# Layer-norm statistics of a graph kernel spread over 25 edge groups, and the node features loaded earlier in the queue

## The edit

The statistics are taken two tiles behind a group's copy instead of five, over 25 groups (2 to 26) instead of ten (0 to 9). The load of X is issued behind the second edge load instead of behind the fourth. VectorE takes the root and the Newton step after its round 6 instead of round 2, just ahead of the first node round. The number of activations for the sums and squares is the same; there are 25 small ones for the means instead of ten. The scratch for the values nobody reads is two tiles instead of five.

```diff
@@ -191,7 +191,7 @@
         h2 = pair_tiles(spare, 2 * PAIR * D)
         update = pair_tiles(spare, 3 * PAIR * D)
         softp = pair_tiles(spare, 4 * PAIR * D)
-        unused = spare[0:NT, 3 * PAIR * D:(3 * PAIR + CT) * D].rearrange("p (t d) -> p t d", d=D)
+        unused = pair_tiles(spare, 3 * PAIR * D)
         spare3 = work[:, J * P + 4 * J * W:]
         out_sumT = spare3[:, 0:2 * PN].rearrange("p (s n) -> p s n", n=PN)
         h_in = spare3[0:NT, 2 * PN:2 * PN + PAIR * D].rearrange("p (t d) -> p t d", d=D)
@@ -401,7 +401,8 @@
 
             for g in range(RING):
                 load_edges(group_edges(g), g, 0)
-            sp.dma_start(X[:, :, :], x_t).then_inc(x_loaded, 16)
+                if g == 1:
+                    sp.dma_start(X[:, :, :], x_t).then_inc(x_loaded, 16)
             with sp.Fori(1, G // RING - 1) as k:
                 for i in range(RING):
                     load_edges(group_edges(k * RING + i), i, k * RING + (i - RING + 1))
@@ -911,45 +912,43 @@
                 act.activation(window_sums[:, slot, :], pB[:, slot, 0:P], ACT.Copy).then_inc(sums_copied, 1)
 
 
-            def tile_sums(c):
-
-                wait_if(act, squares_ready, c * CT)
+            def pair_sums(q):
+
+                wait_if(act, squares_ready, q * PAIR)
                 act.wait_ge(x_loaded, 16)
                 act.sem_inc(sums_turn, 1)
-                for t in range(CT):
-                    act.activation(unused[:, t, :], X[:, bass.ds(c * CT + t, 1), :].squeeze(1), ACT.Copy,
-                                   accum_out=sum1[:, bass.ds(c * CT + t, 1)]).then_inc(tile_sums_ready, 1)
-
-            def tile_squares(c):
-                act.wait_ge(tile_sums_ready, (c + 1) * CT)
+                for t in range(PAIR):
+                    act.activation(unused[:, t, :], X[:, bass.ds(q * PAIR + t, 1), :].squeeze(1), ACT.Copy,
+                                   accum_out=sum1[:, bass.ds(q * PAIR + t, 1)]).then_inc(tile_sums_ready, 1)
+
+            def pair_squares(q):
+                act.wait_ge(tile_sums_ready, (q + 1) * PAIR)
                 act.sem_inc(sums_turn, 1)
-                act.activation(negmean1[:, bass.ds(c * CT, CT)], sum1[:, bass.ds(c * CT, CT)], ACT.Copy,
+                act.activation(negmean1[:, bass.ds(q * PAIR, PAIR)], sum1[:, bass.ds(q * PAIR, PAIR)], ACT.Copy,
                                scale=-1.0 / D).then_inc(mean1_ready, 1)
-                act.wait_ge(mean1_ready, c + 1)
+                act.wait_ge(mean1_ready, q + 1)
                 act.sem_inc(sums_turn, 1)
-                for t in range(CT):
-                    act.activation(unused[:, t, :], X[:, bass.ds(c * CT + t, 1), :].squeeze(1), ACT.Square,
-                                   bias=negmean1[:, bass.ds(c * CT + t, 1)],
-                                   accum_out=squares1[:, bass.ds(c * CT + t, 1)]).then_inc(squares_ready, 1)
-
-            def stats_pair(first_chunk):
-                for i in range(2):
-                    copy_sums1(i, first_chunk + i, 2)
-                    tile_sums(first_chunk + i)
-                    tile_squares(first_chunk + i)
-
-            stats_pair(0)
+                for t in range(PAIR):
+                    act.activation(unused[:, t, :], X[:, bass.ds(q * PAIR + t, 1), :].squeeze(1), ACT.Square,
+                                   bias=negmean1[:, bass.ds(q * PAIR + t, 1)],
+                                   accum_out=squares1[:, bass.ds(q * PAIR + t, 1)]).then_inc(squares_ready, 1)
+
+            def stats_step(slot, g, q):
+                copy_sums1(slot, g, 2)
+                pair_sums(q)
+                pair_squares(q)
+
+            for g in range(STATS_GROUP):
+                copy_sums1(g % 2, g, 2)
             act.wait_ge(lone_offsets_made, 1)
             act.dma_start(lone_table, lone_offsets).then_inc(lone_offsets_stored, 16)
-            with act.Fori(1, CHUNKS // 2) as k:
-                stats_pair(k * 2)
-            for g in range(CHUNKS, STATS_DONE * RING):
+            stats_step(0, STATS_GROUP, 0)
+            with act.Fori(0, PAIRS // 2) as h:
+                stats_step(1, h * 2 + (STATS_GROUP + 1), h * 2 + 1)
+                stats_step(0, h * 2 + (STATS_GROUP + 2), h * 2 + 2)
+            for g in range(STATS_GROUP + PAIRS, NODE_START * RING):
                 copy_sums1(g % 2, g, 2)
             root(var1, rstd1, 1)
-
-            def copy_round(k):
-                for i in range(RING):
-                    copy_sums1(i % 2, k * RING + i, 2)
 
             def make_h1(n, p):
                 wait_if(act, h1_turned, n)
@@ -1025,8 +1024,6 @@
                 if lag >= 2:
                     copy_h2T(p - 2)
 
-            with act.Fori(STATS_DONE, NODE_START) as k:
-                copy_round(k)
             act.wait_ge(weight_copied, 7)
             act.wait_ge(half_made, 1)
             make_h1(0, 0)
@@ -1329,16 +1326,14 @@
             edge_round(0, first=True)
             dve.wait_ge(lone_nodes_loaded, 32)
             dve.tensor_scalar(lone_offsets, lone_nodes, 4.0 * D, None, ALU.mult).then_inc(lone_offsets_made, 1)
-            with dve.Fori(1, STATS_DONE) as k:
+            with dve.Fori(1, NODE_START) as k:
                 edge_round(k)
 
             dve.wait_ge(squares_ready, TILES)
             dve.tensor_scalar(var1[:, :], squares1[:, :], 1.0 / D, LN_EPS, ALU.mult, ALU.add).then_inc(var_ready, 1)
             newton_root(var1[:, :], rstd1[:, :], newton1[:, :], 1)
-            dve.wait_ge(mean1_ready, CHUNKS)
+            dve.wait_ge(mean1_ready, PAIRS)
             dve.tensor_tensor(shift1[:, :], negmean1[:, :], rstd1[:, :], ALU.mult).then_inc(stats_ready, 1)
-            with dve.Fori(STATS_DONE, NODE_START) as k:
-                edge_round(k)
             for p in range(3):
                 edge_round(p + NODE_START, p=p, lag=p)
             with dve.Fori(NODE_START + 3, ROUNDS) as k:
```

More of the change, by code:

```diff
@@ L43 @@
 PAIR = 2
-STATS_DONE = 3
+STATS_GROUP = 2
 NODE_START = 7
@@ L71, in build @@
     PAIRS = TILES // PAIR
-    assert TILES % PAIR == 0 and NODE_START + PAIRS == G // RING + 1 and STATS_DONE < NODE_START - 1
+    assert TILES % PAIR == 0 and NODE_START + PAIRS == G // RING + 1 and STATS_GROUP + PAIRS < NODE_START * RING
     NPAD = N + W
```

## The computation

```python
def _layernorm(x, axis=-1, eps=1e-05):
    m = jnp.mean(x, axis=axis, keepdims=True)
    v = jnp.var(x, axis=axis, keepdims=True)
    return (x - m) / jnp.sqrt(v + eps)

# layer 0: h = node features, W split into node, edge and global part
sums = segment_sum(edge_feats, dst, n); counts = segment_sum(1, dst, n)
mean_edge = sums / max(counts, 1)
out0 = softplus(concat(h, mean_edge, global_feats[0]) @ W.T) - log(2)
# layer 1
q, k, v = h @ Wq.T, h @ Wk.T, h @ Wv.T
alpha = softmax over the edges of one dst of (q[dst] . k[src]) / sqrt(d)
out1 = relu(segment_sum(v[src] * alpha, dst) @ Wp.T + bp + h)

h = maximum(_layernorm(x), 0);  x = x + out0(h)
h = maximum(_layernorm(x), 0);  x = x + out1(h)
```

## The kernel as it stood

| | before |
|---|---|
| time, median of 3 runs | 2513.86 us (2511.36 to 2515.51) |
| the profiled execution | 2514.28 us, span 2512.5 us |
| PE busy | 2182.0 us (87%) |
| PEld busy | 2059.4 us (82%) |
| DVE busy | 1391.1 us (55%) |
| ACT busy | 635.4 us (25%) |
| POOL busy | 1738.1 us (69%) |
| DMA X<-in_x_dram on the chain that ended last | 2% of the span |

### One profiled run, no edit

The page is one execution under the profiler, slowest core; times in us unless marked ns, Lnnn a source line. Parts: engine busy times, 40 slices in busy tenths (PEclk is TensorE's granted clock), DMA queues, the critical chain, the costliest instruction groups (busy, mean ns, idle before and its releaser), DMA issues.

```text
span 2512.5 us, 50637 instructions
## 1 busy us (share of the span) xinstructions
PE 2182.0 (87%) x12445; PEld 2059.4 (82%) x12446; DVE 1391.1 (55%) x2765; ACT 635.4 (25%) x1530; POOL 1738.1 (69%) x1946
## 2 busy tenths in 40 slices
PE   1688888658898989999999999999999999999998
PEld 1576766558888888888888888888998888888888
DVE  3588888624445554555555555555555555555554
ACT  0623333312222222222222222222222222222221
POOL 4365555377777777777777777777777777777772
PEclk8799898655555555555555555555555555555555
DMA  8587777322222222222222222222222222222221
GB/s 165 197 335 254 251 260 248 103 55 55 55 55 54 54 54 55 59 59 60 59 58 58 59 58 58 59 58 58 59 59 58 58 59 59 58 58 59 58 59 28
DMA packets 140742, 227.76 MB, mean 91 GB/s; under 512 B 69644, under 2 KB 99439, under 8 KB 140607
## 3 DMA queue, kind: packets, MB, share of 16 engines
q0 software_dynamic: 50592, 103.71, 16.3%
q1 hardware_dynamic: 77629, 118.97, 15.1%
q10 hardware_dynamic: 12386, 3.73, 0.6%
HBM read 219.86 MB, written 6.42 MB: 90 GB/s over the span
## 4 chain that ended last, share of the span: by engine, by line
POOL 34%; PE 28%; issue 18%; DMA 7%; DVE 7%; SPq 3%; DVEq 2%; ACT 1%; POOLq 0%; ACTq 0%
POOL rows L611 32%; PE pD L825 10%; PE pB L799 7%; PE pA L776 7%; DMA rows<-h_table,srcs 6%; DMA X<-in_x_dram 2%; DVEq L378 1%; SPq L449 1%; DVE work L1230 1%; POOL work L541 1%; PE pB L662 1%; DVE sums_norms L1247 1%; ACT onehot L931 1%; POOL work L545 1%; PE pD L809 1%
## 5 line engine op out<-in xcount | busy, mean ns | idle before, releaser
L611 POOL DMA_INDIRECT rows<-h_table,srcs x1581 | 1493.1, 944 | 493.8 <-issue 485.9
L825 PEld LDWEIGHTS pD<-work,rows 128*128 128x128 f32 x3162 | 733.6, 333 | 4.8 <-DVE work L1452 1.3
L825 PE MATMUL pD<-work,rows 128*128 128x56 f32 x3162 | 718.0, 402 | 1.1 <-DVE work L1452 1.1
L1079 ACT ACTIVATE work<-pA 128x512 f32<-128x512 f32 x496 | 257.1, 518 | 1534.6 <-PE pA L776 1521.8
L776 PE MATMUL pA<-ident,rows 128*128 128x128 f32 x1581 | 454.9, 430 | 185.0 <-DMA rows<-h_table,srcs 181.6
L776 PEld LDWEIGHTS pA<-ident,rows 128*128 128x128 f32 x1581 | 313.8, 242 | 214.7 <-issue 166.8
L799 PE MATMUL pB<-QK,work 128*128 x1612 | 358.7, 418 | 0.7 <-ACT work L1079 0.7
L799 PE MATMUL pC<-QK,work 128*128 x1612 | 356.7, 420 | 0.7 <-ACT work L1079 0.7
L799 PEld LDWEIGHTS pB<-QK,work 128*128 128x128 f32 x1612 | 354.1, 333 | 1.1 <-issue 1.1
L799 PEld LDWEIGHTS pC<-QK,work 128*128 128x128 f32 x1612 | 351.3, 333 | 1.1 <-issue 1.1
L662 PE MATMUL pB<-rows,work 128*64 128x128 f32 x3224 | 243.7, 299 | 8.2 <-DVE work L1230 4.6
(11 more groups left out here) (155 smaller groups left out, 1729.9 us busy)
## 6 DMA issues: line engine op xcount, KB each, us to landing
rows<-in_edge_attr_dram SPq DMA_DIRECT2D x124, 832.0 KB, 6.1
work<-h_table SPq DMA_DIRECT2D x3008, 0.5 KB
rows<-h_table,srcs POOLq DMA_INDIRECT x1581
work<-h_table ACTq DMA_DIRECT2D x960, 0.5 KB
X<-in_x_dram SPq DMA_DIRECT2D x1, 3125.0 KB
h_table<-onehot ACTq DMA_DIRECT2D x25, 125.0 KB
work<-h_table SPq DMA_DIRECT2D x25, 125.0 KB
out_dram<-work SPq DMA_DIRECT2D x25, 125.0 KB
```

Of the source, the lines that this page charges most:

```text
L611: pool.indirect_dma_start(out=rows[:, slot, j, :], out_offset=None, in_=h_table, in_offset=bass.IndirectOffsetOnAxis(ap=srcs[:, slot, j:j ...
L825: mm = pe.matmul(agg_ps, row_tile(rows_slot, half, j), probs[:, j, :], start=(j == 0), stop=(j == J - 1))
L1079: act.activation(rowsT[:, a:b, :], pA[:, 0, 0:(b - a) * P].rearrange("p (j e) -> p j e", e=P), ACT.Copy).then_inc(rowsT_ready, 1)
```

## On the chip

Faster: a run takes 0.63% less time than it did.

The changed kernel takes 2497.73 us (median of 4 runs, 2496.98 to 2498.19) against 2514.20 us before (median of 4): 16.5 us less, ratio 0.9937 with a 95% interval of 0.9924 to 0.9949. The profiled execution takes 2496.98 us with a span of 2495.2 us, against 2512.5 us before.

What follows compares the result with a forecast made beforehand. ScalarE was taken to set the pace where the change acts; 19.5 us from quicker groups, plus 3 us for earlier node features, less 3 us for the root, gave 19.5 us saved: 2494 us, range 2485 to 2505 us.

Steps and rivals of the forecast that it cites:

- the main mechanism: First stage: ScalarE's statistics set the pace; two node tiles a group instead of five spread the same work over more groups.
- The pace of the groups: First stage, 60 to 140 us: 24.2 groups at 2.5 us each take 60.5 us, a saving of 19.5 us.
- the slack that the prediction added by eye: ScalarE's group with two tiles: some 2.15 us by its records, about 2.4 us with the loop's slack, taken as 2.5 us.
- The earlier load of the node features: Start of the first stage: node features landing earlier may give some 3 us.
- The root ahead of the first node round: Wait for root and Newton step, at the first node round instead of group 12, hidden by fewer groups: 3 us charged.
- The rest of the first stage and the second stage: Node rounds after the root, bound by VectorE, keep their length; the untouched second stage passes the first stage's saving on.
- The way to the other side: Node features' load starves PE; 24 groups at over 3.3 us, clock falling: nothing saved, near 2519 us; same 0.03, slower 0.03.

## Review

### Why the prediction was right, and where it missed

The forecast was 2494 us with 2485 to 2505 us as the range; 2497.7 us were measured. The direction and the main mechanism held; of the 19.5 us forecast, 16.5 us came (17.3 us between the two traces). The load of the node features was counted as a gain and gave none; the other terms missed by less than 2 us.

**The main cause.** The gain comes from spreading ScalarE's statistics of the node tiles over 25 edge groups. With five tiles in a group ScalarE took 4.43 us for it, and TensorE, VectorE and the edge loads waited: from 60 to 100 us the DMA share was 0.57 to 0.58. With two tiles a group takes 2.40 us, TensorE does 485 matmuls in these 40 us instead of 236, and the DMA share is 0.95 to 0.98. With the spreading alone, and the load order left as it was, the kernel took 2497.44 us against 2512.54 us, ratio 0.9937, which is the ratio of the whole change. With one more ScalarE copy, worth 0.21 us, in each of the 25 steps it took 2503.30 us, 5.6 us more than the changed kernel, where 25 x 0.21 = 5.3 us: ScalarE still sets the pace there.

**The pace of the groups: right, with some luck.** The prediction took 2.5 us a group and, with 24.2 groups in the 80 us before, a saving of 19.5 us, less 3 us for the root. It built the 2.5 us on 4.18 us for a group before, which is the first group alone; a later one takes 4.43 us. Less three tiles of 0.68 us that is 2.39 us, the step that the trace shows, so the slack that the prediction added by eye was real. Measured from the first sum record to the one-hot of group 28, the root included, the kernel before needs 140.37 - 59.01 = 81.4 us and the changed one 123.12 - 60.61 = 62.5 us: 18.9 us, 2.4 us more than those two terms together. The quicker step is not what makes the difference. There are 25 steps, which with the slower first ones take 60.6 us, and 60.5 us were charged: the count of groups was too low and the pace too slow, and by luck the two cancel. The kernel before needed 1.4 us more than the 80 us, and behind the last step the root and the Newton step took 1.9 us (121.25 to 123.12 us), 1.1 us less than the 3 us.

**The earlier load of the node features: this term failed.** The prediction gave it a gain of some 3 us. With this load moved alone the kernel before gained 3.5 us (2508.99 against 2512.54 us), since the features landed 3.3 us earlier, at 55.75 us. In the changed kernel the same load brought nothing: the first step of the statistics stands behind the copy of group 2, and group 2's edges now wait behind the node features. TensorE idles 20.6 us and starts group 2 at 57.16 us, where with the old load order and the spread statistics it starts at 37.4 us. After that idle time the group's 26 matmuls take 3.25 us instead of 1.74 us, at a granted clock of 0.50 of full speed in that stretch (1.2 GHz) against 1.00 later (2.4 GHz). The first sum record comes at 60.61 us, 1.6 us later than before; 1.0 us of it is the load order, as with the old order it comes at 59.59 us, and the rest is a difference between two traces with the same order. The term was +3 us and became -1.6 us, 4.6 us off; with the 2.4 us of the paragraph above in its favour this makes 2.2 us, the difference between 19.5 us and the traces' 17.3 us. In the medians the load order can't be seen: 2497.73 us with the new one and 2497.44 us with the old one.

**The root ahead of the first node round: a real cost, somewhat more than the 3 us charged.** The prediction charged 3 us, as a wait that fewer groups hide. VectorE is held for 7.3 us, from 113.9 to 121.25 us, where the root of the kernel before held it for 11.1 us ahead of group 12. The node rounds behind it are bound by VectorE, which is busy 43 to 44 of 50 us in them. With the root taken two groups later VectorE's idle time fell to 2.8 us, group 30 began 4.8 us earlier, the first gather came 3.4 us earlier, and the kernel took 2493.56 us, 4.2 us less than the changed one. The prediction had this as VectorE's wait alone. TensorE also idled 6.35 us while VectorE waited, and its two groups after that took 3.25 and 2.53 us instead of 1.74 us each, 2.3 us more; with the later root it idled 1.56 us and kept its full clock. How the 4 us divide between the two is not shown.

**The rest of the first stage and the second stage.** They were forecast to keep their length, and by these two traces they did: the lead was 17.25 us at group 28, 17.3 us at the first gather and 17.3 us at the end. In the traces of the other kernels the lead wandered by 1.3 to 2.5 us on this way, so a change of that size there would not be seen.

**The way to the other side.** It was a starved TensorE with groups at over 3.3 us and a falling clock. The starving came true for one group only, and cost little behind it, as ScalarE sets the pace from there: the granted clock is 0.94 from 60 to 80 us and 1.00 from 80 to 120 us. It falls again behind the root, to 0.83 from 120 to 140 us. The 2519 us named for this way do not follow from its own terms, since 24.2 groups at 3.3 us are the 80 us of before.

### What to carry to other kernels

Side work on an engine that each step of a pipeline passes should be cut so fine that the engine's time in a step lies near that of the slowest other engine or queue; its total may even grow, as long as it is over before its result is needed. When an early load is moved ahead of others, look at what its first user waits for besides it: here the earlier data was useless, since the same move made the group ahead of that user late. A wait for a finished statistic belongs as late in the waiting engine's order as its first user allows, for behind it that engine's own bound work stands still, and here the idle time spread to TensorE and lowered its clock.

### What the runs showed that I had not expected

The load of the node features is slow. While it runs nearly alone, a window of the kernel before shows (columns as in the windows above):

```profile
40.00:50.00 10.00, 0.00 (x0) 0.00 (x0) 0.24 (x1) 0.00 (x0) 1.43 (x2) 0.69 0.36 109
```

A DMA share of 0.36 and 109 GB/s, where the edge loads get 396 GB/s at 0.99. At 109 GB/s the 3,200,000 bytes last 29 us, which is most of the 39 us from issue to use. The tile has 125 partitions, and the edge tiles have 128. The Trainium skill, DMA: Bandwidth & Descriptors, section "Why a DMA increments its semaphore by 16 and not by 1", says that such a load runs on the largest number of engines up to 16 that divides the slowest dimension of both sides. By that rule it is an estimate that 125 partitions get 5 of 16, a share of 0.31, near the 0.36 of the trace. No run here loaded it with another number of partitions, so the cause is argued and not shown.

The first edge load behind the node features holds the queue that issues it: its issue took 32.3 us in the changed kernel and 20.4 us before, where the median is 0.33 us. In the changed kernel this load is that of group 2's edges: its issue lasts from 19.1 to 51.3 us, and the edges land at 57.1 us.

```profile
L400 SPq DMA_DIRECT2D rows<-in_edge_attr_dram x124: 328/333/32288, 17.6 to 442.1; - x124
```

This is the line's row for the changed kernel, with the shortest, median and longest duration in ns.

The extra copy has a record of 0.29 us and lengthened the step by 0.21 us. The Trainium skill, ScalarE: Activation LUTs, section "What ACT_TABLE_LOAD costs", gives an activation with immediate scale and bias 186 ns + 0.833 ns an element, and says that back-to-back ones overlap by about 93 ns. An estimate from these figures is a record of 293 ns for the 128 elements, of which 200 ns remain behind another activation; the trace agrees with both.
